# Reordering the second mixing round's first steps: copies and a scan moved ahead of the first round's exponentials

## The diff under test

In slot 2, and only there, ScalarE's copy_h(1) goes from behind exp_lead(0) to the head of the slot, and copy_k(1) from behind log_bottom(0) to directly behind exp_lead(0), ahead of log_r(0). On VectorE tm_normalise(1) goes ahead of finish_rows (the rows of quarter 2) and cap_r(0), and running_maximum(1) goes ahead of add_logs(0). No instruction is added or removed.

```diff
@@ scalar_program, slot(s)
                 whole(s - 4, square, 0)
+                if s == 2:
+                    copy_h(1)
                 at(s - 2, exp_new)
                 at(s - 2, exp_old)
                 at(s - 2, copy_v)
...
                 mixed_at(s - 2, exp_lead)
-                at(s - 1, copy_h)
+                if s != 2:
+                    at(s - 1, copy_h)
+                if s == 2:
+                    copy_k(1)
                 mixed_at(s - 2, log_r)
...
                 mixed_at(s - 2, log_bottom)
-                at(s - 1, copy_k)
+                if s != 2:
+                    at(s - 1, copy_k)
                 mixed_at(s - 2, inverse)
@@ vector_program, slot(s)
                 mixed_at(s - 3, add_time_mix)
+                if s == 2:
+                    tm_normalise(1)
                 if 2 <= s < NCH:
                     finish_rows(nc, dve, keep, s)
...
                 mixed_at(s - 2, cap_r)
...
-                at(s - 1, tm_normalise)
+                if s != 2:
+                    at(s - 1, tm_normalise)
...
                 whole(s - 3, cmix_k)
+                if s == 2:
+                    running_maximum(1)
                 mixed_at(s - 2, add_logs)
...
-                at(s - 1, running_maximum)
+                if s != 2:
+                    at(s - 1, running_maximum)
                 mixed_at(s - 2, divide)
```

## The program it belongs to

```python
def wkv_scan(k, v, time_decay, time_first):
    w = -jnp.exp(time_decay)
    u = time_first
    def step(carry, kv):
        num, den, mx = carry
        kt, vt = kv
        max_out = jnp.maximum(mx, kt + u)
        e1 = jnp.exp(mx - max_out)
        e2 = jnp.exp(kt + u - max_out)
        out = (e1 * num + e2 * vt) / (e1 * den + e2)
        max_st = jnp.maximum(mx + w, kt)
        e1 = jnp.exp(mx + w - max_st)
        e2 = jnp.exp(kt - max_st)
        return ((e1 * num + e2 * vt, e1 * den + e2, max_st), out)
```

## Where the time went without the edit

| | before |
|---|---|
| time, median of 3 | 536.22 us |
| the profiled execution's own time | 534.72 us |
| its span, slowest core | 532.9 us |
| spans of the 8 cores | 529.4 to 532.9 us |
| busy: TensorE / VectorE / ScalarE / GpSimd | 469.1 / 408.8 / 410.8 / 224.0 us |
| first and last running maximum (16 in all) | start at 356.5 and 487.7 us |

### One profiled run, no edit

The page is one execution under the profiler, slowest core; times in us unless marked ns, Lnnn a source line. Parts: engine busy times, 40 slices in busy tenths (PEclk is TensorE's granted clock), DMA queues, the critical chain, the costliest instruction groups (busy, mean ns, idle before and its releaser), DMA issues. The chain is left out here.

```text
span 532.9 us, 12996 instructions; the slowest of 8 cores (529.4 to 532.9 us)
## 1 busy us (share of the span) xinstructions
PE 469.1 (88%) x4702; PEld 297.8 (56%) x4702; DVE 408.8 (77%) x929; ACT 410.8 (77%) x681; POOL 224.0 (42%) x283
## 2 busy tenths in 40 slices
PE   4889999999999999999899999976999999977765
PEld 1535445545555455455454454555878788865554
DVE  2835564597866878876877589788999999987577
ACT  2679899889797988888988725845999999973564
POOL 5413434234353332533344201046766767656222
PEclk9999999999999999999999999977999999997899
DMA  5455544144342434433440172000000000000000
GB/s 118 79 127 130 107 70 83 34 83 99 60 69 41 73 62 90 80 52 57 73 89 15 30 221 89 1 1 0 1 2 1 2 2 0 2 1 2 0 1 20
DMA packets 15025, 27.54 MB, mean 52 GB/s; under 512 B 6001, under 2 KB 8562, under 8 KB 14706
## 3 DMA queue, kind: packets, MB, share of 16 engines
q1 hardware_dynamic: 14898, 26.65, 24.8%
q10 hardware_dynamic: 64, 0.07, 0.1%
HBM read 9.92 MB, written 0.26 MB: 19 GB/s over the span
## 5 line engine op out<-in xcount | busy, mean ns | idle before, releaser
L684 ACT ACTIVATE att_probs<-slot,att_one 128x1024 f32<-128x1024 f32 x160 | 168.6, 1112 | 31.6 <-PE slot L509 30.7
L945 POOL TENSOR_TENSOR att_features<-att_k_tok 128x544 f32<-128x544 f32 (+1 forms) x61 | 77.5, 1270 | 144.1 <-DVE att_probs L845 144.1
L845 DVE SCALAR_TENSOR_TENSOR att_probs<-att_probs,att_causal 128x1024 f32<-128x1024 f32 (+1 forms) x80 | 83.7, 1046 | 49.3 <-ACT att_probs L684 49.2
L562 PE MATMUL sums<-att_probs,att_v_strips 128*32 128x256 f32 (+2 forms) x1280 | 80.1, 383 | 2.2 <-DVE att_probs L845 2.2
L509 PE MATMUL slot<-att_q_rows,att_k_rows 32*128 32x128 f32 (+2 forms) x640 | 51.6, 337 | 15.7 <-ACT att_probs L684 12.5
L509 PEld LDWEIGHTS slot<-att_q_rows,att_k_rows 32*128 32x128 f32 x640 | 33.7, 183 | 48.5 <-ACT att_probs L684 31.1
L562 PEld LDWEIGHTS sums<-att_probs,att_v_strips 128*32 128x32 f32 x1280 | 34.4, 109 | 40.7 <-issue 29.6
L684 ACT ACTIVATE att_probs<-slot,att_far_bias 128x1024 f32<-128x1024 f32 x32 | 33.9, 1109 | 2.5 <-PE slot L521 2.5
L132 POOL TENSOR_TENSOR rec_rstd<-rec_var_eps,rec_neg_half 128x8 f32<-128x8 f32 (+1 forms) x8 | 10.0, 1256 | 53.2 <-DVE rec_var_eps L125 53.2
L1604 PE MATMUL mix_bank<-mix_c_xk,mix_from_ck 128*128 128x256 f32 x112 | 29.3, 406 | 2.4 <-DVE mix_c_xk L1920 1.2
L1621 PE MATMUL mix_bank<-mix_from_cv,mix_relu 128*128 128x128 f32 x224 | 27.6, 276 | 2.1 <-ACT mix_relu L1768 2.1
(11 more groups left out here) (291 smaller groups left out, 1146.4 us busy)
## 6 DMA issues: line engine op xcount, KB each, us to landing
att_k_rows<-att_k_rows SPq DMA_DIRECT2D x92, 64.0 KB, 2.3
att_q_rows<-att_q_lo SPq DMA_DIRECT2D x64, 64.0 KB, 2.3
att_x_T<-in_xT SPq DMA_DIRECT2D x4, 512.0 KB, 5.5
att_k_lo_second<-att_k_lo SPq DMA_DIRECT2D x32, 64.0 KB, 3.3
rec_x_in_tok<-in_x SPq DMA_DIRECT2D x4, 512.0 KB, 6.4
num<-y_strips SPq DMA_DIRECT2D x60, 32.0 KB
den<-y_strips SPq DMA_DIRECT2D x60, 32.0 KB
mix_from_ck<-in_cm_kT SPq DMA_DIRECT2D x1, 1024.0 KB, 7.8
```

The source lines that it names most:

```text
L562: mm = nc.tensor.matmul(sums[row_tiles[h], start:start + width], v_strips[:, tile, HPG * gi + h, :], of_quad(g, q)[:, h, to:to + width], s ...
L684: nc.scalar.activation(of_quad(g, q)[:, 2 * pair:2 * pair + 2, :], slot_of("quad", (g, q, pair))[:, :].rearrange("p (h c) -> p h c", h=2), ...
L845: nc.vector.scalar_tensor_tensor(diag, diag, 1.0, causal[:, None, :].to_broadcast([P, HPG * DIAGONALS[q], P]), ALU.add, ALU.mult).then_inc ...
L945: nc.gpsimd.tensor_tensor(features[:, :, here].rearrange("p n (s f) -> p n s f", f=TERMS), terms.rearrange("p n (a f) -> p n a f", a=1).to ...
```

## Forecast, written ahead of the run

Round 0's chain was taken to set the pace around slots 2 and 3, VectorE from about 373 us. No work is removed; a division 1.2 us later gave 536.2 + 1.2 = 537.4 us, range 535.8 to 538.6.

## Timing with the edit

The edit hardly moved the run time (+0.34%).

The changed kernel took 538.2 us (median of 20 runs), the kernel before 536.12 us beside it (20 runs). The ratio is 1.0034, with a 95% interval from 1.0024 to 1.0044: slower by about 1.8 us (0.0034 x 536.1).

A forecast was written before the change was run, and what follows sets the result against it.

The forecast's parts named there:

- The turn of round 1 stands behind values(0), so it gains at most 0.1 us.: TensorE's order: values(0) ends at 359.25, so round 1's turn, begun at 359.35, can start at most 0.1 us earlier.
- h(1) is copied 1.1 us earlier, exp_new(0) runs 2.3 us later, the denominator 2 us later.: ScalarE: h(1) copied at about 359.9, not 361.03; exp_new(0) waits until about 360.3; denominator's scan from 359.2 to about 361.2.
- Part comes back: ScalarE recovers part of the 2 us: exponentials and copy of v issue back to back, copy_h no longer behind exp_lead.
- The division 1.2 us later.: Round 0's division, and with it output(0) at 364.43, was put 1.2 us later, an estimate from the profile rows.
- The running maximum ahead of the logarithms' sum takes a little.: Round 1's running maximum ahead of round 0's logarithms' sum takes a little of the recovered time; no size given.
- Round 1's maximum about unchanged: Round 1's running maximum was to come at about the same time despite the earlier keys.
- Everything behind shifts by as much.: Receptance(1) and values(1), from 365.44, and everything behind them shift by the division's 1.2 us.
- From about 373 us on VectorE is busy 7.90 of 8 us.: From about 373 us VectorE is nearly full, 7.90 of 8 us, so time lost before is not won back.
- The way to the other side: Earlier keys and maximum start round 1's exponentials earlier; filling shortens by 1.1 us to 535.1; faster by over 0.2%: 0.12.

## Review

### Why the prediction was right in its main line, and what it mis-sized

The main cause of the measured slowdown is that ScalarE stands idle at the early copy of h(1), with round 0's exponentials waiting behind it. One pair of variants differs in that copy alone. With only round 1's rows normalised early, the mean span of the eight cores in the timed runs was 0.1 us above the kernel before (0.3 below to 0.6 above) and the time 1.0011 of it. With the copy of h(1) at the head of the slot as well, the mean span was 1.4 us above (1.0 to 1.8) and the time 1.0031. The whole change took 1.0034. With the copy moved behind the exponentials, and all else of the change kept, the mean span was 0.6 us above (0.2 to 1.1); with the stand lengthened by later rows it was 2.3 us above and the time 1.0059.

The delay passes on through round 0's division, which releases output(0) and with it round 1's receptance and values on TensorE. Counted from round 0's running maximum and averaged over the cores, the division came 1.19 us later (8.68 against 7.49), of 1.67 us that were lost to the end of the profiled execution and about 1.8 us in the timed runs.

How much the stand costs differs by core. Three of the eight cores of the changed kernel ran receptance and values of round 0 at the lower of TensorE's two levels (matmuls of 1.06 us, where the same took 0.59 at the upper) and divided at 9.23 to 9.40 us behind round 0's maximum (the late cores); the other five divided at 8.26 to 8.40. Without the stand all eight divided at 7.94 to 7.99. So it was worth 1.3 to 1.4 us at the division of the three, and 0.3 at that of the others. On those others the running maximum ahead of the logarithms' sum was the larger part in the trace: with it put back the division came at 7.82 and not at 8.27, 0.45 us earlier. The timed runs do not show that gain (mean span still 1.5 us above, time 1.0033). The early rows pushed the denominator's scan back by 0.34 us. These parts overlap and do not simply add up.

- **Which way, and how much.** The forecast was 537.4 us with slower by over 0.2% as the likeliest case; measured were a ratio of 1.0034 and a median of 538.2 us. The direction and the mechanism were those forecast; the size of 1.2 us was too small by a third.
- **"The turn of round 1 stands behind values(0), so it gains at most 0.1 us."** The order held, the figure did not. Before the change the turn began 0.05 us behind the normalised rows on all eight cores, at 2.87 to 2.88 us behind round 0's maximum: the rows held it, and the end of the values fell near it on six cores only. With the early rows it began at 1.62 on five cores, 1.3 us earlier, and at 2.57, 0.3 us earlier, on the three on which the values then held it.
- **"h(1) is copied 1.1 us earlier, exp_new(0) runs 2.3 us later, the denominator 2 us later."** Measured on average: 2.0 us earlier, 1.4 later, 1.1 later. Only the three late cores came near the forecast (exp_new 1.9 to 2.1 later, denominator 1.6 to 1.8).
- **"Part comes back" between the denominator and the division.** Of 2 us, 0.8 was to come back. None did: that stretch took 4.88 us on average against 4.75 before. With the maximum put back it took 4.44, so 0.3 us did come back and the maximum's place used them up.
- **"The division 1.2 us later."** It was 1.19 on average, and that agreement is luck. A delay of the denominator forecast twice too large was offset by a recovery that did not come, and the average conceals 0.8 us on four cores, 0.9 on one and 1.7 to 1.9 on three.
- **"The running maximum ahead of the logarithms' sum takes a little."** Mis-sized: 0.45 us at the division. The scan lasted 1.21 us and not 0.75, and the sum waited for it. "Round 1's maximum about unchanged" held on average only (6.67 against 6.82): it came 0.4 to 0.6 us earlier on five cores and 0.4 to 0.6 later on three.
- **"Everything behind shifts by as much."** This step failed: from the division to the third maximum another 0.25 us were lost. On core 1 of the changed kernel 0.19 of it was lost in the division itself, which took 0.59 us with a GpSimd instruction of round 1 already running, where it took 0.40 before; output(0) began 0.64 us behind the division's start and not 0.46, and receptance(1) 1.66 behind it and not 1.47. All eight cores show the longer division (0.59 to 0.60 against 0.40), and it is back at 0.40 where the maximum was put back. Behind the third maximum another 0.23 us were lost on average, which is small beside the scatter of single cores.
- **"From about 373 us on VectorE is busy 7.90 of 8 us."** The row read for it covers 389 to 397 us. From 373 to 381 us VectorE was busy 7.69, from 381 us on 7.90. The conclusion, that time lost before is not won back, held on average.
- **The way to the other side**, in which earlier keys shorten the filling of the pipeline, did not come: earlier keys left TensorE idle for 5.15 us before output(0), since its next product needs the gated rows of round 0.

That one late step holds all behind it agrees with the Trainium skill, PSUM — Partial Sum Buffer, section "Engine vs sequencer instructions", by which the queues of ScalarE, VectorE and GpSimd are strictly first in, first out; here a ready exponential stood 1 to 2 us behind a copy that was not.

What stays open: how the slowest core, which is the time, comes about. In the changed kernel the core with the longest span was not one of the three with a late division, and the times with the maximum put back (1.0033) and with the copy of h(1) behind the exponentials (1.0028) cannot be told from the change's own; only the mean over the cores tells them apart. Nor is it shown what the 0.6 us are that remain with the copy out of the way, or why the division's delay with only the rows early (0.3 us on five cores) does not show in the timed runs. The times within a slot rest on one profiled execution of each variant.

### What to carry to other kernels

A step may be moved ahead on an engine that takes its steps in written order only as far as its own input will be ready by the time that the steps behind it are; look up when its producer can run, in the producer engine's written order, before moving the consumer. In the filling of a pipeline the older round's chain sets when the shared engine goes on, so work of the younger round belongs in the gaps of that chain and not at its head. Even there it won nothing here: none of the seven orders tried was shown to be faster than the order before. Read such a gap on all cores, since where the wait is for TensorE its length goes with the granted clock (2.13 us on one core and 3.21 on another). Compare the mean span of the cores as well as the slowest: it separated variants that the time of the slowest core did not.

### What the runs showed of the hardware that was not expected

The same two matmuls of the values took 1.06 us on some cores and 0.59 on others of one execution, and which cores changed from run to run. In the kernel before this hardly reached the division (7.46 against 7.50 us behind round 0's maximum); with a wait for TensorE put on the chain it became 1.1 us (8.27 against 9.40).

A pause on TensorE did not always end at the lower level: with only the rows early, after idle times of 3.17 and 3.32 us on two cores of one execution, the keys took 1.22 and 1.06 us on the one and 0.70 and 0.59 us on the other.

VectorE's instructions were longer when a GpSimd instruction on 128x256 operands ran beside them: the scan of a maximum took 1.21 us beside the sum of the numerator (GpSimd from 364.48 to 365.21), and 0.75 us when it came later. The division took 0.59 us where a GpSimd instruction on operands of that size had begun 0.32 us before it, and 0.40 where that began 0.16 or 0.17 us behind it. The scan of the denominator took 1.19 us beside the product with v, and 0.75 us where that product began 0.3 us or more behind it. The Trainium skill, SBUF — State Buffer, section "Who interferes with whom", says that a VectorE instruction with two SBUF inputs contends with a GpSimd instruction that reads SBUF, over a read interface that they share; these scans, with two or more inputs in SBUF, agree with it. No run here took the GpSimd instruction away to show it.
